# Moving expert 0's first low slices to GpSimd, splitting its second weights around the scatters, and releasing the routing tables in two parts

**Profiler page.** The page is one execution under the profiler, slowest core; times in us unless marked ns, Lnnn a source line. Parts: engine busy times, 40 slices in busy tenths (PEclk is TensorE's granted clock), DMA queues, the critical chain, the costliest instruction groups (busy, mean ns, idle before and its releaser), DMA issues. The chain is left out here.

```text
span 904.9 us, 17409 instructions
## 1 busy us (share of the span) xinstructions
PE 840.5 (93%) x5538; PEld 642.2 (71%) x5538; DVE 583.6 (64%) x1061; ACT 388.1 (43%) x627; POOL 491.2 (54%) x391
## 2 busy tenths in 40 slices
PE   3998899999999989999999999887999999999990
PEld 3485677777776544566666664467999999999990
DVE  5345666677665163677878782597888866876524
ACT  0231144455455422236464647242554654565420
POOL 0000177677777830046767677564897655568123
PEclk9999999999999999999999999879999999999995
DMA  9237564354343004023233422562457357376325
GB/s 308 96 140 246 149 188 112 93 127 123 98 118 97 15 5 93 1 71 69 66 89 71 93 53 53 217 241 90 158 214 257 108 212 262 104 266 233 115 70 161
DMA packets 62808, 119.49 MB, mean 132 GB/s; under 512 B 13688, under 2 KB 46712, under 8 KB 62736
## 3 DMA queue, kind: packets, MB, share of 16 engines
q1 hardware_dynamic: 54160, 103.82, 38.0%
q10 hardware_dynamic: 6528, 8.49, 2.9%
q0 software_dynamic: 2048, 6.29, 2.2%
HBM read 66.40 MB, written 22.81 MB: 99 GB/s over the span
## 5 line engine op out<-in xcount | busy, mean ns | idle before, releaser
L1108 DVE TENSOR_REDUCE mhalf<-ps 128x1 f32<-128x512 f32 x384 | 243.7, 682 | 96.3 <-PE ps L774 92.4
L1366 ACT ACTIVATE prob<-ps 128x1024 f32<-128x1024 f32 x192 | 190.5, 1026 | 202.1 <-PE ps L795 97.3
L642 POOL TENSOR_TENSOR qf<-qf,prob 128x1024 f32<-128x1024 f32 x79 | 188.4, 2385 | 16.2 <-POOL qf L642 8.2
L774 PE MATMUL ps<-km,qm 96*128 96x512 f32 x384 | 144.5, 453 | 7.1 <-DVE mhalf L1108 6.0
L785 PE MATMUL ps<-qa,ka 97*128 97x512 f32 x384 | 145.9, 423 | 1.6 <-issue 1.4
L774 PEld LDWEIGHTS ps<-km,qm 96*128 96x128 f32 x384 | 112.8, 320 | 30.7 <-DVE mhalf L1108 12.7
L981 PE MATMUL ps<-w_hi,h 128*128 128x384 f32 x384 | 113.3, 338 | 0.5 <-DVE h L1282 0.5
L703 POOL TENSOR_TENSOR w_lo<-w_raw,w_hi 128x384 fp32r<-128x384 f32 x96 | 108.2, 1158 | 0.0
L795 PE MATMUL ps<-prob,va 128*32 128x256 f32 x1536 | 107.5, 385 | 0.0
L785 PEld LDWEIGHTS ps<-qa,ka 97*128 97x128 f32 x384 | 68.9, 190 | 47.5 <-ACT prob L1366 28.0
L638 POOL TENSOR_TENSOR qf<-prob 128x1024 f32<-128x1024 f32 x24 | 57.4, 2391 | 77.7 <-ACT prob L1366 77.7
(11 more groups left out here) (171 smaller groups left out, 1250.6 us busy)
## 6 DMA issues: line engine op xcount, KB each, us to landing
w_raw<-in_w SPq DMA_DIRECT2D x48, 768.0 KB, 7.3
qa<-parts SPq DMA_DIRECT2D x72, 128.0 KB, 2.4
ka<-parts SPq DMA_DIRECT2D x72, 128.0 KB, 2.4
qb<-heads SPq DMA_DIRECT2D x12, 512.0 KB, 3.5
xs<-xs SPq DMA_DIRECT2D x8, 576.0 KB, 4.7
heads<-r_hi SPq DMA_DIRECT2D x6, 512.0 KB, 4.5
heads<-r_lo SPq DMA_DIRECT2D x6, 512.0 KB, 4.9
qm<-parts SPq DMA_DIRECT2D x24, 128.0 KB, 2.3
```

What stands on the lines that cost most here:

```text
L642: pool.tensor_tensor(acc[b], acc[b], prob[:, n % NP, :], ALU.add).then_inc(a_ok[L], 1)
L774: mm(ps[:, MAX_BANK[i], :], qm[b][0:kr, qt:N:TT], km[b][0:kr, half * HALF:(half + 1) * HALF], start=True, stop=True).then_inc(sm_ok[L], 1)
L1108: v.tensor_reduce(mhalf[:, b, qt, half:half + 1], ps[:, MAX_BANK[i], :], AX.X, ALU.max).then_inc(mx_ok[L], 1)
L1366: act.activation(prob[:, s % NP, :], ps[:, 3 + 2 * (s % 2):5 + 2 * (s % 2), :].rearrange("p a b -> p (a b)"), ACT.Exp).then_inc(p_ok[L], 1)
```

**Starting point.**

- time, median of 3 runs: 906.45 us (906.34 to 906.6)
- profiled execution: 906.7 us, its span 904.9 us
- busy in the span: PE 840.5 us (93%), VectorE 583.6 (64%), GpSimd 491.2 (54%), ScalarE 388.1 (43%)
- granted TensorE clock, mean: 0.976
- 577 to 583 us: PE busy 2.81 of 6 us, clock 0.84
- 583 to 588 us: PE busy 5.00 of 5 us, clock 0.51
- 588 to 600 us: PE busy 8.44 of 12 us, clock 0.92
- 600 to 606 us: PE busy 6.00 of 6 us, clock 0.50
- 606 to 611 us: PE busy 4.80 of 5 us, clock 0.77
- 614 to 628 us: PE busy 10.14 of 14 us, clock 0.88
- 628 to 690 us: PE busy 62 of 62 us, clock 1.00

**Reference program.**

```python
t = t + _L1_attn_ref(_ln_t(t), L1_attn_w_qkv, L1_attn_w_proj, L1_attn_b_proj)
t = t + _L1_ffn_ref(_ln_t(t), gate_w, gate_b, w1, b1, w2, b2)

def _L1_ffn_ref(x, gate_w, gate_b, w1, b1, w2, b2):
    xr = x.reshape(B * T, C)                      # 1024 x 384
    probs = jax.nn.softmax(xr @ gate_w.T + gate_b, axis=-1)
    topv, topi = jax.lax.top_k(probs, 2)
    topv = topv / jnp.sum(topv, axis=-1, keepdims=True)
    tok_w = zeros((N, E)).at[arange(N)[:, None], topi].add(topv)
    for e in range(8):
        h = relu(xr @ w1[e].T + b1[e])            # 384 -> 1536
        y = h @ w2[e].T + b2[e]                   # 1536 -> 384
        out = out + tok_w[:, e:e + 1] * y
```

**Change tried.** Three things change. VectorE no longer makes the low parts of expert 0's first weights: GpSimd does, in 12 slices of its own, ahead of the low parts of the tokens (`tn_lo`), and ScalarE makes the high parts from tile step 2 on and not from 5; the loads of the first weights are issued ahead of those of the second. GpSimd's split of expert 0's second weights no longer stands first: one third comes ahead of the scatters and two thirds behind them. The tables are converted and released in two parts: the chunk bounds first, then VectorE's `xT_lo` copies, then the rows; PE waits for the first part alone, ScalarE and the DMA queue's engine for both.

```diff
--- before.py
+++ after.py
@@ -48,8 +48,7 @@
 SLICE = KT * HID // HC
 REACH = KT * HID + SLICE
 WEAVE = {4: (0, 1), 5: (2, 3), 6: (4, 5), 7: (6, 7), 8: (8, 9), 9: (10, 11)}
-HIGH_FIRST = (5, 6, 7, 8)
-LOW_FIRST = {6: (0, 1), 7: (2, 3), 9: (4, 5, 6, 7, 8, 9, 10, 11)}
+HIGH_FIRST = (2, 3, 4, 5)
 STORE_AT = (8, 9, 10, 11)
 STORE_LAST = (1, 2, 3, 4)
 ROWS = 2 * N + SUBS * P
@@ -566,9 +565,9 @@
                         sp.wait_ge(ld_m[1][i], 32 * NH // 2)
                         sp.wait_ge(ld_a[1][i], 96 * NH // 2)
                     for q in range(WQ):
+                        load_first(sp, 0, 0, q)
+                    for q in range(WQ):
                         load_second(sp, 0, 0, q)
-                    for q in range(WQ):
-                        load_first(sp, 0, 0, q)
 
             sp.wait_ge(pj_mm[1], TT)
             for dst, name in ((first[:], "low"), (rules[:], "rules"), (lanes[:], "lanes")):
@@ -585,7 +584,7 @@
                 sp.wait_ge(x_mm, n * SUBS + SUBS)
                 sp.dma_start(xs[:], xs_dram[bass.ds(row, SUBS * P), :].rearrange("(s p) c -> p s c", p=P)).then_inc(x_ld, 16)
 
-            sp.wait_ge(cum_ok, 1)
+            sp.wait_ge(cum_ok, 2)
             sp.wait_ge(scattered, 16 * 2 * TT)
             for e in range(NE):
                 b = e % 2
@@ -689,10 +688,10 @@
                     pool.sem_inc(pool_in, 1)
                     add_bias()
 
-            def split_second(e):
+            def split_second(e, pieces=range(WQ)):
 
                 b, turns = e % 2, e // 2
-                for q in range(WQ):
+                for q in pieces:
                     pool.wait_ge(ld_1[b][WQ + q], 16 * (turns + 1))
                     pool.sem_inc(pool_in, 1)
                     for c in range(q * WC, (q + 1) * WC):
@@ -704,11 +703,16 @@
                                            ALU.subtract).then_inc(w2_ok[b], 1)
 
             pool.wait_ge(st_ok[1], TT * NH)
-            split_second(0)
+            for n in range(HC):
+                pool.wait_ge(w1_hi_ok, n + 1)
+                pool.sem_inc(pool_in, 1)
+                cols = slice(n * SLICE, (n + 1) * SLICE)
+                pool.tensor_tensor(w1_lo[0][:, cols], w1_raw[0][:, cols], f(w1_hi[0][:, cols]), ALU.subtract).then_inc(w1_ok, 1)
             for tt in range(TT):
                 pool.wait_ge(tn_hi_ok, tt + 1)
                 pool.sem_inc(pool_in, 1)
                 pool.tensor_tensor(tn_lo[:, tt, :], tn[1][:, tt, :], f(tn_hi[:, tt, :]), ALU.subtract).then_inc(tn_lo_ok, 1)
+            split_second(0, (0,))
             pool.wait_ge(where_ok, 1)
             pool.wait_ge(tn_ok[1], TT)
             pool.wait_ge(zero_st, 16 * 3)
@@ -718,6 +722,7 @@
                         out=xs_dram[:, :], out_offset=bass.IndirectOffsetOnAxis(ap=where_i[:, r, tt:tt + 1], axis=0),
                         in_=tn[1][:, tt, :], in_offset=None).then_inc(scattered, 16)
 
+            split_second(0, (1, 2))
             pool.wait_ge(x_mm, 2 * SUBS)
             pool.wait_ge(scattered, 16 * 2 * TT)
             for e in range(1, NE):
@@ -1155,9 +1160,6 @@
 
                 v.wait_ge(biased, L + 1)
                 for tt in range(TT + 1):
-                    if L == 1:
-                        for n in LOW_FIRST.get(tt, ()):
-                            low_slice(0, n, n + 1, None)
                     if tt < TT:
                         v.wait_ge(pj_mm[L], tt + 1)
                         v.tensor_tensor(t[:, tt, :], t[:, tt, :], ps[:, tt % 5, 0:C], ALU.add).then_inc(t_ok, 1)
@@ -1170,9 +1172,6 @@
                         v.tensor_scalar(tn[L][:, tt - 1, :], t[:, tt - 1, :], mv[:, tt - 1, 0:1], rstd[:, tt - 1:tt],
                                         ALU.subtract, ALU.mult).then_inc(tn_ok[L], 1)
 
-
-            for n in LOW_FIRST[TT + 1]:
-                low_slice(0, n, n + 1, None)
 
             v.wait_ge(lg_mm, 1)
             own(v.tensor_tensor(lg[:], ps[:, 7, 0:TT * NE].rearrange("p (t e) -> p t e", e=NE),
@@ -1237,6 +1236,11 @@
             own(v.tensor_tensor(fold[:], first[:], steps[:].unsqueeze(1).broadcast_to([P, NE, NE]), ALU.mult))
             own(v.tensor_reduce(table[:, BEGIN:BEGIN + NE], fold[:], AX.X, ALU.add))
             own(v.tensor_tensor(table[:, NE:NE + 1], table[:, NE - 1:NE], steps[:, NE - 1:NE], ALU.add))
+            own(v.tensor_copy(table_i[:, BEGIN:BEGIN + NE + 1], table[:, BEGIN:BEGIN + NE + 1]))
+            v.sem_inc(cum_ok, 1)
+            for k in range(KT):
+                v.wait_ge(x_mm, 2 * SUBS)
+                v.tensor_copy(xT_lo[:, k, :], ps[:, KT + k, 0:WIDE]).then_inc(x_ok, 1)
 
 
             marks = [P, CHUNKS + 1, NE]
@@ -1250,12 +1254,8 @@
             own(v.tensor_tensor(spot[:], spot[:], within[:], ALU.mult))
             own(v.memset(table[:, START - 1:START], float(2 * N)))
             own(v.tensor_reduce(table[:, START:START + CHUNKS + 1], spot[:], AX.X, ALU.add))
-            own(v.tensor_copy(table_i[:], table[:]))
+            own(v.tensor_copy(table_i[:, ROW:TABLE], table[:, ROW:TABLE]))
             v.sem_inc(cum_ok, 1)
-
-            for k in range(KT):
-                v.wait_ge(x_mm, 2 * SUBS)
-                v.tensor_copy(xT_lo[:, k, :], ps[:, KT + k, 0:WIDE]).then_inc(x_ok, 1)
             own(v.tensor_tensor(w8[:], taken[:, 0:TT, :], pr[:], ALU.mult))
             own(v.tensor_reduce(s8[:], w8[:], AX.X, ALU.add))
             own(v.reciprocal(s8[:], s8[:]))
@@ -1459,7 +1459,7 @@
             act.wait_ge(x_mm, 2 * SUBS)
             for k in range(KT):
                 act.activation(xT_hi[:, k, :], ps[:, k, 0:WIDE], ACT.Copy).then_inc(x_hi_ok, 1)
-            act.wait_ge(cum_ok, 1)
+            act.wait_ge(cum_ok, 2)
             for e in range(NE):
                 begin = act.value_load(table_i[0:1, BEGIN + e:BEGIN + e + 1], min_val=e, max_val=CHUNKS - 1)
                 end = act.value_load(table_i[0:1, BEGIN + e + 1:BEGIN + e + 2], min_val=e + 1, max_val=CHUNKS)
```

**Forecast.** The prediction took latency to bound the kernel from the second attention to expert 0, and a full PE from there on. Logits 6.5 us sooner plus 0.8 us from the tables gave about 7.3 us: 899.6 us, range 896.5 to 903.0.

**After the run.** The edit cost 1.8% of the run time.

The changed kernel takes 924.17 us (median of 4 runs, 915.04 to 928.53), the kernel before 906.53: a ratio of 1.0181, 95% interval 1.0103 to 1.0259. It is slower, whether by more or less than 2% the interval leaves open, and its runs lie far apart. The profiled run is the shortest of the four, 915.04 us with a span of 913.2 us.

A forecast was written before the change was run, and what follows sets the result against it.

The forecast's parts named there:

- an earlier start of expert 0 arrives at the end nearly whole: From expert 0's first matmul on, PE is full, so nearly all of the earlier start should shorten the kernel.
- a little for VectorE slowed by GpSimd working beside it: A small unsized loss on VectorE, expected besides 0 to 1 us lost waiting for second weights.
- The logits: After layer norm and gate: the gate's logits start near 599.3 instead of 605.79 us, 6.5 us sooner.
- the slices between the tiles: Layer norm: four low slices leave VectorE, about 5.2 us in all, partly hidden, counted as 3 to 4 us.
- the gate's matmuls at a higher clock: Gate on PE: with tiles closer together, matmuls run near the upper clock, saving 2 to 3 us more.
- the slices ahead of the logits: Eight low slices on VectorE, 6.23 us, nearly all hidden by the gate's matmuls: only 0.6 us directly gained.
- The routing: VectorE's work between logits and token selection, part of the latency-bound front; no change in its length was counted.
- The tables in two parts: Before expert 0: VectorE's xT_lo copies follow the selection's last matmul, gaining 0.8 us more.
- GpSimd's schedule: Slices until about 592 us, scatters at about 612.5, then a wait of about 0.5 us for second weights.
- the way I had feared: GpSimd becomes the bound, its work late by more than the 7 us gained: about 909 us; chance of slower 0.05.

**Why the prediction was wrong.**

Forecast were 899.6 us, a gain of 7; measured 924.17 against 906.53, a loss of 18. The step that failed is that an earlier start of expert 0 arrives at the end nearly whole, with VectorE slowed only "a little" by GpSimd beside it: expert 0 did start 3.1 us sooner behind the attention, but the experts' matmuls then took 269.84 us and not 255.46. The front of the stage was read rightly up to the logits, and too high by 3.5 us from there on.

**The main cause.** Moving two thirds of expert 0's second weights straight behind the scatters makes GpSimd run on from its last indirect DMA issue into bursts of four casts and four subtractions without a pause, and in that state VectorE's subtractions are kept out for a whole burst or more (the lockout). In the profiled run, the shortest of the four at 915.04 us, seven of them took 4.07 to 4.77 us (normally 0.2 to 0.6), the split activations `h` came late, PE stood still for 10.0 us in three waits and then ran at clock 0.50, in all 15.2 us between expert 0's start and its 225th matmul. With that one part applied to the kernel before, and nothing else of the change, it took 934.57 us against 906.43, and one operation of 0.42 us was held for 34.2 us while PE waited 25.05. The same kernel with one pause of 0.17 us behind the scatters took 908.57, and the whole change with that pause 909.89. With the split undone and the rest of the change kept, the time was 907.24.

**It isn't the amount of work.** I had allowed for "a little for VectorE slowed by GpSimd working beside it". With every cast and subtraction kept but made in turn, each subtraction behind a 0.18 us pause, the changed kernel took 904.67 us. The Trainium skill, page "SBUF — State Buffer", section "Who interferes with whom", says that a VectorE instruction with two SBUF inputs contends with a GpSimd instruction that reads SBUF, as an exclusive lock. The trace agrees that they shut each other out (two slices take 1.03 us alone and 2.15 beside a burst in the kernel before). The same section of the Trainium skill has whoever issues first hold the pair for the whole instruction while the other blocks; here the measurement decides: the one kept out was blocked through four instructions, and once through 48.

**What stays open.** Why the missing pause matters isn't shown. It isn't the length of the train: in the kernel before, GpSimd's casts and subtractions ran on for 48 us without a gap and no VectorE operation took over 1.37 us, but there GpSimd had waited 1.75 us behind its last scatter's issue. A VectorE slice begun 0.4 us ahead of a burst ended in turn in the kernel before, and only 4.77 us after its begin in the changed one. The longer runs of the changed kernel (up to 928.53 us) weren't profiled; that they hold longer lockouts, as the 934 us kernel did, is an inference.

**The logits: right, 0.7 us short.** Taking the 12 low slices off VectorE was to bring the gate's logits forward by 6.5 us: 3 to 4 by the slices between the tiles, 2 to 3 by the gate's matmuls at a higher clock, 0.6 by the slices ahead of the logits. Against the end of the attention they came 5.83 us sooner, and all three terms are there. The gate's last 24 matmuls began 2.93 us sooner (PE before, then after):

```profile
598.66 1.45 PE L919 MATMUL ps<-gate,xnT 128*128 128x8 f32 x6 [3.36 <-ACT xnT L1406]
```

```profile
593.45 0.83 PE L924 MATMUL ps<-gate,xnT 128*128 128x8 f32 x6 [0.89 <-ACT xnT L1406]
```

From there to the last of them it took 4.19 us and not 6.56, a gain of 2.37 (granted clock 0.66 over 594 to 600 us, against 0.50 over 600 to 606 before). The logits then followed 0.04 us behind the gate and not 0.57.

**The routing: missed.** I took VectorE's routing to keep its length. GpSimd's third of the second weights (596.84 to 602.96 us) now lies beside it: the two 512-element comparisons took 1.38 and 1.37 us and not 0.69, two smaller operations 1.10 and 0.58 us and not 0.22 and 0.23, and from logits to choice 8.24 us passed and not 5.62. In the kernel that had only the split around the scatters, where GpSimd was done with that third before the routing began, it took 5.64 us again. With all three thirds beside the routing, the eight one-hot operations took 6.21 us and not 2.46. They are tensor_scalar operations, and the section of the Trainium skill named above says that these can enter a two-port mode that contends with GpSimd, when their operands meet its conditions; the trace agrees in the slowdown, though it doesn't show the mode.

**The tables in two parts: 0.8 us forecast, nothing measured.** From the end of the selection to expert 0's first matmul it is 3.12 us before and 3.22 after. VectorE's `xT_lo` did come sooner (done 1.32 us behind the selection and not 2.15), but PE's first matmul stands 2.0 us behind the end of ScalarE's `xT_hi` before and 2.1 after: in its program the wait for `xT_hi` comes ahead of the reading of the chunk bounds. So ScalarE and these reads set the start after the change. Before it two paths of the same length ended together, as the first matmul also stood 0.97 us behind `xT_lo`, and shortening one of them gave nothing. That the tables in one part can cost time shows in the kernel that had only the split around the scatters, where the selection ended 10.9 us behind the choice and not 12.15: `xT_lo` was done 3.67 us behind the selection, and the first matmul stood 4.64 us behind it, again 0.97 us behind `xT_lo`.

**GpSimd's schedule: right in the main.** I put the end of its slices at 592 us, the scatters at 612.5 and a wait of 0.5 us for second weights. They came at 587.2 and 613.5 (12 slices in 11.87 us), and PE waited for no second weights of expert 0. So the loss didn't come by the way I had feared, GpSimd's own work coming late.

**And without the lockout?** The front's own gain is 5.83 - 2.62 - 0.10 = 3.1 us, not 7.3. In the changed kernel with the one pause expert 0 began 56.32 us after the attention and not 60.35, yet in the profiled run (907.0 us) the experts' matmuls took 261.19 us and not 255.46: 1.55 us at a clock still low at their start, and some 4.2 beside expert 1, with one PE wait of 3.00 us for `h`. GpSimd, which before paused 3.91 us there and let VectorE catch up, now had its late thirds of expert 0 pushed in front and no pause. Its median was 909.89 us; a change of 0.3% that its interval doesn't tell from none.

**What to carry to other kernels.**

When work is moved on an engine "off the critical path", look at what the neighbour that it slows does in the new place, and ask not only for the sum of both but for who gets a turn: here a train of instructions begun straight behind indirect DMA issues held up an operation of 0.4 us for 34 us, and a train as long, begun behind a wait, held up none. Leave GpSimd a short wait between an issue of indirect DMAs and a train of element-wise work. Casts and subtractions in turn did as well here, and cost nothing that the time shows (904.67 us). An idle gap of a helper engine is also slack for its neighbour, so an earlier start is only worth what the next stage's weakest engine can keep up with.

**What the runs showed of the hardware.**

- A VectorE subtraction of 256 columns with both inputs in SBUF lasted 34.2 us while GpSimd ran 48 casts and subtractions back to back; in the 915 us run the casts let VectorE through (0.52 to 0.85 us an operation) and only the subtractions didn't.
- A gap of 0.17 us in GpSimd's train right behind the indirect DMA issues made the difference between 934.57 and 908.57 us. A train of 48 us begun behind a wait of 1.75 us let VectorE through everywhere (1.37 us at most).
- While VectorE is locked out GpSimd's burst of four subtractions takes 3.83 to 3.93 us; taking turns it takes up to 4.77.
- Behind a PE wait of 4.51 us the granted clock was 0.66, then 0.50 (1.2 GHz) over some 12 us in which PE was busy in 6.5, and matmuls of 384 columns took 0.52 us in place of 0.33.
